# Experts of the first layer on pairs of samples, and a new order of a step in the transformer layers

## The chip, the cores and the metric

The kernel runs on one core of a Trainium2 chip. Time is device time in microseconds (us), from the start to the end of one execution. The kernel before took 1374.28 us in the median of 3 runs (1372.86 to 1377.78). The engines are TensorE (PE, with PEld for its weight loads), VectorE (DVE), ScalarE (ACT), GpSimd (POOL) and SyncE (SP), which here only issues transfers.

## The reference, cut to what matters

Sixteen samples of 256 tokens with 128 features pass four sub-layers, each behind a modulated layer norm and each added back through a gate row. The two that the change touches are the second and the third:

```python
def _L0_ffn_ref(x, ...):            # H = 128, D = 512, E = 8 experts, all of them on every token
    q, k, v = x @ Wq + bq, x @ Wk + bk, x @ Wv + bv
    attn = softmax(einsum('bqh,bkh->bqk', q, k) * scale)
    x = x + (einsum('bqk,bkh->bqh', attn, v) @ Wo + bo)
    gates = softmax(x @ Wg + bg)                       # one weight per token and expert
    hmid = relu(einsum('bsh,ehd->bsed', x, W1) + b1)
    eout = einsum('bsed,edh->bseh', hmid, W2) + b2
    return x + einsum('bse,bseh->bsh', gates, eout)

def _L1_attn_ref(x, ...):           # two transformer layers, 2 heads of 64
    for i in range(2):
        xl = ln(x); q, k, v = ...; q, k = rotary(q, k)
        x = x + softmax(q k^T / 8) v @ wo
        hid = ln(x) @ w1 + b1                          # 128 -> 512
        x = x + (hid * sigmoid(1.702 * hid)) @ w2
```

## The kernel before, in words

Everything stays on the chip: `X` holds all samples, tokens on the partitions. Four stages follow one another, A (retention), B (attention and eight dense experts, `_L0_ffn_ref`), C (the two transformer layers) and D (routed experts). Each stage is a software pipeline over samples. In step i every engine works on samples i, i-1, i-2 and so on, each at another point of its way, in an order that is written out by hand. Semaphores are the only link between engines, and each engine takes its instructions strictly in order.

**Stage B.** A step has 16 slots `k`. In each slot TensorE does two of the 32 hidden blocks of one sample's experts: for each block a first product (W1, 128 hidden units for 256 tokens) and, three slots later, the second one (W2). A product is three matmuls (`product`, lines 263 to 265), since both operands are split into a high and a low part: high by high, low by high, high by low. Between the slots' products stand the small operations of the attention of younger samples. The hidden blocks take this way: TensorE writes a bank (4 or 5 in turn), ScalarE reads it twice through Relu, to `r_b` (line 818) and rounded to `hi_b` (line 819), and VectorE subtracts to get `lo_b` (line 909). W1 of slot k waits for ScalarE's slot k-2, as only two banks take hidden blocks.

The gates belong to tokens, which lie along the columns of the experts' output. So TensorE spreads each gate column over 128 partitions by a transpose (line 682, four of them for two experts, in bank 1), VectorE copies that bank to `G_b` (line 841), multiplies the expert's output by it (line 844), and GpSimd adds it to the sum `sT` (line 926). When a sample's eight experts are through, TensorE transposes the sum back (line 340), VectorE multiplies by the gate row (line 595) and GpSimd adds to `X` (line 600).

**Stage C.** A step of the transformer layers runs on TensorE in this order: scores of sample i-3 (line 1004), attention times values of i-4 (1016), queries and keys (1027) and values (1032) of i-2, output projection of i-4 (1040), transposes of i-5 (335), hidden products of i-6 into banks 1 and 2 (`product`), second projection of i-7 (1071), transposes of the probabilities of i-3 (1081), transposes of i-1 (335). ScalarE's order is: `atc` of i-4 (1100), four exponentials of i-3 (1109), the copy of the values of i-2 (1116), `h2T` and its rounding of i-5 (1123, 1127), eight activations of the hidden blocks of i-6 (1137, 1138), two copies of the transposed probabilities of i-3 (1145, 1148), `hT` of i-1 (1155). VectorE's order begins with the row maxima of i-3 (1171) and their negation (1176). Up to step 14 VectorE and GpSimd also prepare the input of stage C (`modulate_dve`, `modulate_pool`); in the steps of the second layer VectorE also does `gate_z` (line 1250).

## Time and profile before

| what | value |
|---|---|
| median of 3 runs | 1374.28 us |
| the profiled execution, its own time | 1369.27 us |
| its span | 1367.1 us |
| TensorE busy | 1225.8 us, 90% |
| VectorE busy | 1037.2 us, 76% |
| ScalarE busy | 999.8 us, 73% |
| GpSimd busy | 512.3 us, 37% |
| mean granted TensorE clock | 0.963 |

The span is what lies between the first and the last instruction; the own time is 2.2 us more. The busy time of TensorE counts overlapping matmuls once, and the end of a matmul is modelled, so the pace of matmuls is read from the distance of their starts and not from their durations. Stage B runs from about 180 to 681 us and stage C from about 681 to 1020 us.

### The profile page before, as it was taken

What the parts mean: (1) busy time and instruction counts of PE and PEld (TensorE: products, weight loads), DVE (VectorE), ACT (ScalarE), POOL (GpSimd) and SP (SyncE); (2) the same over time, 40 slices, a digit from 0 to 9 for tenths busy, and PEclk for the clock granted to TensorE, in tenths of its full rate; (3) what the DMA queues carried; (4) which work ended last, traced back from release to release, by engine and by line L of the source; (5) the groups of instructions that cost most, each with busy time, mean ns of one, the idle gap of its engine ahead of it and who ended that gap; (6) DMA issues with size and microseconds to landing.
All of it is one profiled execution on the core that took longest, in us unless ns stands there. A gap on an engine that the chain in (4) does not pass through costs nothing.

```text
span 1367.1 us, 31453 instructions
## 1 busy us (share of the span) xinstructions
PE 1225.8 (90%) x9376; PEld 1077.2 (79%) x9376; DVE 1037.2 (76%) x3073; ACT 999.8 (73%) x2787; POOL 512.3 (37%) x741
## 2 busy tenths in 40 slices
PE   4999859999999999999868889999966999899997
PEld 3888739999999999999746778887854666678886
DVE  4778556777777777767678899988867888677775
ACT  1444439999989999999737778887864998556665
POOL 1455413432223232323353432222227652245555
PEclk8999969999999999999979999999997999999999
DMA  7000020000000000000000000000000000000001
GB/s 283 6 8 8 9 118 1 3 4 4 4 2 2 2 2 2 2 5 3 7 22 17 12 13 1 1 7 8 6 17 24 19 19 1 1 13 13 24 14 30
DMA packets 23643, 25.21 MB, mean 18 GB/s; under 512 B 2016, under 2 KB 22496, under 8 KB 23152
## 3 DMA queue, kind: packets, MB, share of 16 engines
q1 hardware_dynamic: 23536, 23.91, 5.4%
q8 instruction: 52, 0.85, 0.3%
q14 instruction: 55, 0.45, 0.1%
HBM read 21.70 MB, written 2.20 MB: 17 GB/s over the span
## 4 chain that ended last, share of the span: by engine, by line
PE 31%; DVE 11%; issue 6%; ACT 5%; POOL 1%; DVEq 0%; DMA 0%; POOLq 0%; ACTq 0%
PE bank L263 5%; PE bank L1071 4%; PE bank L264 4%; PE bank L265 4%; PE bank L1440 4%; DVE w_d L1567 2%; PE bank L1004 2%; PE bank L1016 2%; DVE st L290 1%; PE bank L1027 1%; PE bank L1081 1%; DVE xn L327 1%; PE bank L335 1%; ACT w_a L1458 1%; DVE w_d L1171 1%
## 5 line engine op out<-in xcount | busy, mean ns | idle before, releaser
L818 ACT ACTIVATE w_ab<-bank,pb 128x256 f32<-128x256 f32 x512 | 259.2, 506 | 16.1 <-PE bank L265 14.3
L909 DVE TENSOR_TENSOR lo_b<-w_ab,hi_b 128x512 fp32r<-128x512 f32 x256 | 185.4, 724 | 109.8 <-ACT hi_b L819 106.8
L819 ACT ACTIVATE hi_b<-bank,pb 128x256 fp32r<-128x256 f32 x512 | 261.9, 511 | 0.0
L926 POOL TENSOR_TENSOR sT<-sT,w_b 128x256 f32<-128x256 f32 x112 | 103.4, 923 | 260.2 <-DVE w_b L844 260.0
L263 PE MATMUL bank<-xp_hi,w_hi 128*128 128x256 f32 x512 | 166.8, 326 | 6.6 <-ACT hi_b L819 6.0
L263 PE MATMUL bank<-hi_b,w_hi 128*128 128x256 f32 x512 | 143.3, 280 | 0.3 <-DVE lo_b L909 0.3
L265 PE MATMUL bank<-xp_hi,w_lo 128*128 128x256 f32 x512 | 143.0, 279 | 0.0
L265 PE MATMUL bank<-hi_b,w_lo 128*128 128x256 f32 x512 | 142.9, 279 | 0.0
L264 PE MATMUL bank<-lo_b,w_hi 128*128 128x256 f32 x512 | 142.9, 279 | 0.0
L264 PE MATMUL bank<-xp_lo,w_hi 128*128 128x256 f32 x512 | 142.9, 279 | 0.0
L311 POOL TENSOR_TENSOR ve<-mv,epsilons 128x2 f32<-128x2 f32 x128 | 34.1, 267 | 230.4 <-DVE mv L294 230.2
L1778 POOL TENSOR_TENSOR w_a<-w_a 128x512 f32<-128x512 f32 x64 | 83.1, 1299 | 86.4 <-ACT w_a L1529 86.0
L263 PEld LDWEIGHTS bank<-xp_hi,w_hi 128*128 128x128 f32 x512 | 96.4, 188 | 12.2 <-ACT hi_b L819 10.6
L264 PEld LDWEIGHTS bank<-xp_lo,w_hi 128*128 128x128 f32 x512 | 96.7, 189 | 1.5
L335 PE MATMUL bank<-pm,xn 128*128 128x128 f32 x256 | 51.0, 290 | 51.6 <-DVE xn L327 37.3
L263 PEld LDWEIGHTS bank<-hi_b,w_hi 128*128 128x128 f32 x512 | 96.0, 188 | 0.5 <-DVE lo_b L909 0.5
L265 PEld LDWEIGHTS bank<-hi_b,w_lo 128*128 128x128 f32 x512 | 96.1, 188 | 0.0
L265 PEld LDWEIGHTS bank<-xp_hi,w_lo 128*128 128x128 f32 x512 | 96.1, 188 | 0.0
L264 PEld LDWEIGHTS bank<-lo_b,w_hi 128*128 128x128 f32 x512 | 96.0, 187 | 0.0
L314 POOL TENSOR_TENSOR rs<-ve,nhalf 128x2 f32<-128x2 f32 x128 | 91.5, 715 | 10.0
L1513 ACT ACTIVATE w_a<-bank 128x512 f32<-128x512 f32 x72 | 43.1, 598 | 65.7 <-PE bank L265 64.8
L1440 PEld LDWEIGHTS bank<-pd,w_e 128*128 128x128 f32 x576 | 76.1, 193 | 6.5 <-issue 0.4
(244 smaller groups left out, 3632.9 us busy)
## 6 DMA issues: line engine op xcount, KB each, us to landing
pw<-in_pw SPq DMA_DIRECT2D x1, 4096.0 KB, 14.7
gate<-modrow SPq DMA_DIRECT2D x64, 64.0 KB, 2.9
modb<-modrow SPq DMA_DIRECT2D x32, 128.0 KB, 2.9
X<-in_x SPq DMA_DIRECT2D x4, 512.0 KB, 10.9
out<-X SPq DMA_DIRECT2D x8, 256.0 KB, 2.8
pd<-in_pd SPq DMA_DIRECT2D x1, 1993.0 KB, 10.0
pa<-in_pa SPq DMA_DIRECT2D x1, 1921.5 KB, 10.3
pc<-in_pc SPq DMA_DIRECT2D x2, 773.5 KB, 5.1
```

Source lines behind the costliest of these rows:

```text
L263: nc.tensor.matmul(out, w_hi, x_hi, start=start, stop=False)
L264: nc.tensor.matmul(out, w_hi, x_lo, start=False, stop=False)
L265: return nc.tensor.matmul(out, w_lo, x_hi, start=False, stop=stop)
L314: nc.gpsimd.tensor_tensor(out=rs[k][:, p, :], in0=(msq[k] if rms else ve[k])[:, p, :], in1=nhalf[:, 0:NT], op=ALU.pow).then_inc(L["rs"], 1)
L335: ins = nc.tensor.transpose(bank[:, t * 128:(t + 1) * 128], xn[k][:, p, t, :], ident)
L818: nc.scalar.activation(r_b[:, k % 2, x], src, ACT.Relu, bias=bias)
L819: ins = nc.scalar.activation(hi_b[:, k % 4, x], src, ACT.Relu, bias=bias)
L909: nc.vector.tensor_tensor(out=lo_b[:, k % 4, :], in0=r_b[:, k % 2, :], in1=hi_b[:, k % 4, :].bitcast(fp32), op=ALU.subtract).then_inc(SB[" ...
L926: nc.gpsimd.tensor_tensor(out=sT[:, p, :], in0=sT[:, p, :], in1=gated_b[:, e % 2, :], op=ALU.add).then_inc(SB["s"], 1)
L1071: ins = nc.tensor.matmul(banks[7][:, t * 128:(t + 1) * 128], gl[:, c, t * 128:(t + 1) * 128], w2, start=(c == 0), stop=(c == 3))
L1440: ins = nc.tensor.matmul(banks[4 + q][:, t * 128:(t + 1) * 128], hidd[:, q, t * 128:(t + 1) * 128], w2D[:, e, :], start=True, stop=True)
L1778: nc.gpsimd.tensor_tensor(out=summed[:, m % 2, :, :], in0=summed[:, m % 2, :, :], in1=scaled[:, k % 2, :, :], op=ALU.add).then_inc(SF["acc ...
```

## The change

In stage B the experts now take two samples together. A matmul of a product has 512 columns (two samples of 256 tokens) and not 256; a slot has one hidden block for both samples. The hidden blocks use three banks (1, 4 and 5), which is possible since bank 1 no longer takes the gates. ScalarE's Relus have 512 columns. The gates of a sample are transposed once (line 692 after, 16 rows), copied out by ScalarE, stored to device memory (`gates`), and read back by SyncE as rows spread over all 128 partitions, two transfers of 128 KB for each expert of a pair. The pair's experts begin in step 4, one step later than a single sample's did. The loop is written out in full and no longer a loop of the engines. In stage C the maxima are taken negated (one instruction less), VectorE does `norm_apply` of i-5 first and both `norm_stats` earlier, ScalarE copies the values ahead of the exponentials, and the hidden products go to bank 2 first.

```diff
-        SLOTS = E0 * CH // 2
+        PAIRS = B // 2
+        CHUNKS = E0 * CH
+        SLOTS_S = CHUNKS // 2
+        W2_BEHIND, GATED_BEHIND = 3, 4
+        h_banks = [banks[k] for k in (1, 4, 5)]
+        def chunk_at(i, k, behind):
+            g = (i - 4) * SLOTS_S + k - behind
+            return divmod(g, CHUNKS) if 0 <= g < PAIRS * CHUNKS else (None, None)
...
         def pe_b(pe):
-                    if k % 4 == 0 and chunks_slot(s, k, 4):
-                        for e in range(2):
-                            for t in range(NT):
-                                src = gates_b[:, p, t, 2 * q + e:2 * q + e + 1].to_broadcast([128, 128])
-                                ins = nc.tensor.transpose(banks[1][:, e * T + t * 128:e * T + (t + 1) * 128], src, ident)
-                        ins.then_inc(SB["ge_mm"], 1)
+                    if k == 1 and r is not None:
+                        pe.wait_ge(LB["h"], LB.n("h", i))
+                        pe.wait_ge(SB["gt"], SB.n("gt", r * 3 + 3))
+                        nc.tensor.transpose(banks[0][0:NT * E0, 0:128], gates_b[:, r % 2, :], ident)\
+                            .then_inc(SB["gT_mm"], 1)
...
-                        pe.wait_ge(SB["r"], SB.n("r", m_ * SLOTS + k - 1))
-                        for c in range(2):
-                            w = slice((2 * k + c) * 128, (2 * k + c + 1) * 128)
-                            ins = product(banks[4 + k % 2][:, c * T:(c + 1) * T], w1_hi[:, w], w1_lo[:, w],
-                                          xp_hi[:, p3, :], xp_lo[:, p3, :], True, True)
+                        pe.wait_ge(SBP["r"], SBP.n("r", m * CHUNKS + c - 2))
+                        w = slice(c * 128, (c + 1) * 128)
+                        product(h_banks[(m * CHUNKS + c) % 3][:, :], w1_hi[:, w], w1_lo[:, w],
+                                xp_hi[:, m % 2, :, :].rearrange("p a n -> p (a n)"),
+                                xp_lo[:, m % 2, :, :].rearrange("p a n -> p (a n)"), True, True)\
+                            .then_inc(SBP["h"], 1)
...
         def act_b(act):
-                        for c in range(2):
-                            nc.scalar.activation(r_b[:, k % 2, x], src, ACT.Relu, bias=bias)
-                            ins = nc.scalar.activation(hi_b[:, k % 4, x], src, ACT.Relu, bias=bias)
+                        nc.scalar.activation(r_b[:, g % 3, :], h_banks[g % 3][:, :], ACT.Relu, bias=bias)
+                        nc.scalar.activation(hi_b[:, c % 4, :], h_banks[g % 3][:, :], ACT.Relu, bias=bias)\
+                            .then_inc(SBP["r"], 1)
...
         def dve_b(dve):
-                            nc.vector.tensor_copy(G_b, banks[1][:, :]).then_inc(SB["ge"], 1)
...
+                        dve.wait_ge(g_in[e % 2], (m * E0 + e) // 2 * 32 + 32)
+                        nc.vector.scalar_tensor_tensor(out=gated_b[:, e % 2, :], in0=banks[6 + e % 2][:, :],
+                                                       scalar=b2B[:, e:e + 1], in1=G_b[:, e % 2, :],
+                                                       op0=ALU.add, op1=ALU.mult).then_inc(SBP["gd"], 1)
...
         def sp_b(sp):
+            def load_gates(m, e):
+                for p in range(2):
+                    sp.wait_ge(g_stored[p], (m + 1) * 16)
+                sp.wait_ge(SBP["gd"], SBP.n("gd", m * E0 + e - 1))
+                for p in range(2):
+                    row = gscratch_d[2 * m + p:2 * m + p + 1, e * T:(e + 1) * T].rearrange("a n -> (a n)")
+                    sp.dma_start(G_b[:, e % 2, p * T:(p + 1) * T], row.partition_broadcast(128)).then_inc(g_in[e % 2], 16)
...
         def pe_c(pe):
-                    for j in range(2):
+                    for j in (1, 0):
...
         def dve_c(dve):
+                if s.live(5):
+                    norm_apply(dve, L2, 1, s.b(5), s.p(5), Z, row=s.row(5))
                 if s.live(3):
-                        nc.vector.reduce_max(tiny_c[:, 0, h * NT:(h + 1) * NT],
-                    nc.vector.tensor_scalar(tiny_c[:, 1, :], tiny_c[:, 0, :], -1.0, None, ALU.mult)\
+                        nc.vector.tensor_reduce(top_c[:, s.p(3), h * NT:(h + 1) * NT],
+                                                banks[3 + h][:, :].rearrange("p (t n) -> p t n", t=NT), AX, ALU.max,
+                                                negate=True).then_inc(S["mx"], 1)
```

TensorE in stage B, in a step of the main part: before, the four gate transposes (line 682) and the output projection (700) between two products:

```order
L264 MATMUL bank<-lo_b,w_hi 128x256
L265 MATMUL bank<-hi_b,w_lo 128x256
L682 MATMUL bank<-pm,w_b 128x128 x4
L700 MATMUL bank<-w_ab,pb 128x256
L263 MATMUL bank<-xp_hi,w_hi 128x256
L264 MATMUL bank<-xp_lo,w_hi 128x256
```

and after the change, the new gate transpose (692) and the queries and keys (698) between two products:

```order
L268 MATMUL bank<-xp_hi,w_hi 128x512
L269 MATMUL bank<-xp_lo,w_hi 128x512
L270 MATMUL bank<-xp_hi,w_lo 128x512
L268 MATMUL bank<-hi_b,w_hi 128x512
L269 MATMUL bank<-lo_b,w_hi 128x512
L270 MATMUL bank<-hi_b,w_lo 128x512
L692 MATMUL bank<-pm,w_b 16x128
L698 MATMUL bank<-hT,pb 128x256 x2
```

The group of four gate transposes, which stood in four slots of a step, is gone; one transpose of 16 rows per sample has come, and the products are half as many and twice as wide.

ScalarE in stage C, from `atc` of one step to the exponentials or `h2T`. Before:

```order
L1100 ACTIVATE w_a<-bank,pc 128x256
L1109 ACTIVATE w_a,w_d<-bank,w_d 128x256 x4
L1116 ACTIVATE vt<-bank 128x2x128
L1123 ACTIVATE h2T<-bank,pc 128x256
L1127 ACTIVATE h_hi_c<-h2T 128x256
```

and after the change (1151 is `atc`, 1157 the values, 1166 the exponentials, 1174 `h2T`):

```order
L1151 ACTIVATE w_a<-bank,pc 128x256
L1157 ACTIVATE vt<-bank 128x2x128
L1166 ACTIVATE w_a,w_d<-bank,w_d 128x256 x4
L1174 ACTIVATE h2T<-bank,pc 128x256
L1178 ACTIVATE h_hi_c<-h2T 128x256
```

The copy of the values has moved ahead of the four exponentials; all that follows on ScalarE stands as it did.

## Rows read from the trace of the kernel before

**Rows 1.** Stretches: length, busy PE, PEld, DVE, ACT, POOL (instructions), PEclk, DMA, GB/s.

```profile
181.00:203.00 22.00, 13.94 (x45) 9.95 (x45) 11.60 (x37) 10.15 (x25) 1.78 (x4) 0.60 0.47 184
...
203.00:677.00 474.00, 466.79 (x3763) 456.38 (x3761) 354.39 (x778) 434.70 (x1183) 150.36 (x172) 1.00 0.01 3
```

**Rows 2.** Line 263 of stage B: count, ns min/median/max, first and last start.

```profile
L263 PE MATMUL bank<-xp_hi,w_hi x512: 276/280/469, 203.6 to 672.7; 128*128 128x256 f32 x171
...
L263 PE MATMUL bank<-hi_b,w_hi x512: 276/280/383, 208.9 to 676.5; 128*128 128x256 f32 x171
```

**Rows 3.** TensorE in stage B, in order of time: start, duration, line.

```profile
503.03 0.60 PE L682 MATMUL bank<-pm,w_b 128*128 128x128 f32 x4
...
503.59 0.28 PE L264 MATMUL bank<-xp_lo,w_hi 128*128 128x256 f32 x1
...
509.08 0.28 PE L263 MATMUL bank<-hi_b,w_hi 128*128 128x256 f32 x1
...
510.73 0.28 PE L265 MATMUL bank<-hi_b,w_lo 128*128 128x256 f32 x1
...
513.13 1.02 PE L705 MATMUL bank<-qk 128*128 128x256 f32 x4
...
514.11 0.28 PE L264 MATMUL bank<-xp_lo,w_hi 128*128 128x256 f32 x1
```

**Rows 4.** TensorE in stage D, products with 512 columns.

```profile
1245.12 0.40 PE L264 MATMUL bank<-h_lo,w_hi 128*128 128x512 f32 x1
...
1246.05 0.39 PE L265 MATMUL bank<-h_hi,w_lo 128*128 128x512 f32 x1
```

**Rows 5.** Waits in stage B: us in total, times, longest.

```profile
PEld bank L263 <- ACT hi_b L819: 10.6, 28, 0.6
...
PE bank L263 <- ACT hi_b L819: 6.0, 19, 0.4
```

**Rows 6.** ScalarE in stage D, an activation of 512 columns and the next.

```profile
1245.78 0.60 ACT L1513 ACTIVATE w_a<-bank 128x512 f32<-128x512 f32 x1 [2.02 <-PE bank L265]
...
1246.28 0.88 ACT L1529 ACTIVATE w_a<-bank,w_d 128x128 f32<-128x128 f32 x3
```

**Rows 7.** TensorE in the first steps of stage B: queries and keys of two samples.

```profile
195.79 1.91 PE L695 MATMUL bank<-hT,pb 128*128 128x256 f32 x4
...
206.28 0.59 PE L695 MATMUL bank<-hT,pb 128*128 128x256 f32 x2
```

**Rows 8.** Transfers, 200 to 700 us: count, KB, us to landing.

```profile
gate<-modrow SPq DMA_DIRECT2D x14, 64.0 KB, 2.9
...
modb<-modrow SPq DMA_DIRECT2D x6, 128.0 KB, 3.0
```

**Rows 9.** Chain that ended last, stage C: second projection, once a step.

```profile
748.66 1.80 PE bank L1071 x16
...
811.93 1.80 PE bank L1071 x16
...
830.41 1.78 PE bank L1071 x16
...
892.44 1.78 PE bank L1071 x16
...
978.88 1.79 PE bank L1071 x16
```

**Rows 10.** Two steps of stage C without modulation or gate row, in order of time.

```profile
836.03 0.47 ACT L1109 ACTIVATE w_a<-bank,w_d 128x256 f32<-128x256 f32 x1
...
836.27 0.61 PE L1032 MATMUL bank<-pc,hT 128*128 128x128 f32 x4
...
842.38 0.66 ACT L1148 ACTIVATE w_a<-bank 128x512 f32<-128x512 f32 x1
...
843.15 1.09 PE L1016 MATMUL bank<-w_a,vt 128*64 128x256 f32 x8
```

**Rows 11.** Engines in six steps of stage C with modulation.

```profile
748.66:811.93 63.27, 55.38 (x411) 45.22 (x410) 56.22 (x236) 47.46 (x139) 24.89 (x48) 1.00 0.05 13
```

More of the change, by code:

```diff
@@ L728, in step @@
-                    if k == 13 and a is not None:
+                    if k == 7 and pair_done(i) is not None:
+                        f = pair_done(i)
+                        pe.wait_ge(SBP["s"], SBP.n("s", f * E0 + E0))
+                        pe.wait_ge(LB["h"], LB.n("h", i))
+                        pe.wait_ge(SB["gT"], SB.n("gT", i - 2))
+                        for c in range(2 * NT):
+                            ins = nc.tensor.transpose(banks[0][:, c * 128:(c + 1) * 128],
+                                                      summed_b[f % 2][:, c * 128:(c + 1) * 128], ident)
+                        ins.then_inc(SBP["fs"], 1)
@@ L729, in step @@
+                    if k == 8 and o is not None:
+                        pe.wait_ge(SB["v"], SB.n("v", o + 2))
+                        pe.wait_ge(SB["at"], SB.n("at", o + 1))
+                        nc.tensor.matmul(banks[2][:, 0:T], col(PACK_B, pb, "wo"), at_b, start=True, stop=True)\
+                            .then_inc(SB["wo"], 1)
+                    if k == 10 and a is not None:
                         pe.wait_ge(SB["p"], SB.n("p", a * NT + NT))
@@ new lines, in step @@
+                    if k == 13 and a is not None:
+                        pe.wait_ge(SB["pt"], SB.n("pt", a + 1))
+                        pe.wait_ge(SB["xp"], SB.n("xp", a))
+                        pe.wait_ge(SB["v"], SB.n("v", a + 1))
+                        for c in range(NT):
+                            ins = nc.tensor.matmul(banks[2][:, 0:T], vt[:, 0, c, 0:128], PT_b[:, c, :],
+                                                   start=(c == 0), stop=(c == 1))
+                        ins.then_inc(SB["av"], 1)
@@ L773, in step @@
+            for i in range(B + LAG_B):
+                step(i)
+        def act_b(act):
+            def step(i):
+                n, a, o, r = sample(i), sample(i - 1), sample(i - 2), sample(i - 3)
+                if i == 1:
                     split_act(act, pw[:, NW:2 * NW], w2_hi, NW, SPLIT_BLOCKS)
-                for k in range(SLOTS):
-                    if k == 3 and a is not None:
+                for k in range(SLOTS_S):
+                    if k == 1 and a is not None:
                         act.wait_ge(SB["qk_mm"], SB.n("qk_mm", a + 1))
@@ L920, in step @@
+            for i in range(B + LAG_B):
+                step(i)
+        def pool_b(pool):
+            def step(i):
+                n = sample(i)
+                for k in range(SLOTS_S):
+                    m, c = chunk_at(i, k, GATED_BEHIND)
+                    if m is not None and c % CH == CH - 1:
+                        e = c // CH
+                        pool.wait_ge(SBP["gd"], SBP.n("gd", m * E0 + e + 1))
                         if e == 0:
-                            pool.wait_ge(SB["fs"], SB.n("fs", b - 1))
@@ new lines, in step @@
+                    if k == 6 and n is not None:
+                        norm_rstd(pool, LB, 0, n, n % 2)
+                    if k == 9 and pair_done(i) is not None:
+                        f = pair_done(i)
+                        pool.wait_ge(SBP["y"], SBP.n("y", f + 1))
+                        nc.gpsimd.tensor_tensor(out=X[:, 2 * f:2 * f + 2, :, :], in0=X[:, 2 * f:2 * f + 2, :, :],
+                                                in1=yt[:, :, :, :], op=ALU.add).then_inc(SBP["x"], 1)
+            for i in range(B + LAG_B):
+                step(i)
```

414 lines of the change are left out of this document (197 added, 217 removed).

## The prediction

> **What bounds the kernel now.** I read the busy times by stretch first. From 203 to 677 us, in the part of stage B with experts, TensorE is busy for 466.8 of 474 us at full granted clock, ScalarE for 434.7, VectorE for 354.4 and GpSimd for 150.4 [rows 1]. So stage B is TensorE's, with ScalarE close behind. Then the waits of that stretch: the only ones of size that TensorE has are for ScalarE's `hi_b` (line 819), 10.6 us on the weight load and 6.0 us on the matmul, partly the same moments [rows 5]. The first product begins at 203.6 and the last group at 676.5 us, 512 matmuls in each of six groups, 3072 in all [rows 2], so this part takes 473 us. Then the order of time on TensorE, for the pace: from 509.08 to 510.73 there are 14 starts, 0.118 us each [rows 3]. Products are 3072 x 0.118 = 362 us of the 473.
>
> In stage C the chain of waits gives the length of a step by the start of line 1071: (811.93 - 748.66) / 6 = 10.55 us in steps with modulation, (892.44 - 830.41) / 7 = 8.86 in those without it, (978.88 - 892.44) / 9 = 9.60 in those with the gate row [rows 9]. In the 8.86 ones TensorE has no wait that shows; in the 10.55 ones VectorE is busy for 56.2 / 6 = 9.4 us a step [rows 11].
>
> **Stage B, part by part.** The sum is made against the profiled execution's 1369.27 us.
>
> Wider products: half as many matmuls, with 512 columns. Stage D has such products already, and their pace is (1246.05 - 1245.12) / 4 = 0.2325 us [rows 4]. 1536 x 0.2325 = 357 us, against 362: -5. This is the smallest part of the gain, as a matmul here costs its columns and nearly nothing besides.
>
> A page speaks for far more. The Trainium skill ("TensorE: Matmul & The Clock Gate", Back-to-back issue gap) gives about 131 ns as the sustained distance of matmuls with 512 columns. By it the products would take 1536 x 0.131 = 201 us and the kernel would gain 161 us; the trace's 0.2325 us for the same form disagrees, and the sum goes by the trace.
>
> Gates: the group of four transposes (line 682) moves what follows it from 2 x 0.118 to 503.59 - 503.03 + 0.118 = 0.68 us, which is 0.44 us for the group [rows 3]. There are 16 x 4 = 64 groups: -28.2. The one transpose per sample that comes instead is a quarter of a group, 16 x 0.11 = +1.8. VectorE loses its copies of bank 1 as well, which is off the path.
>
> Waits for ScalarE: they end if ScalarE has room. A slot has about 1.40 us of products (six matmuls of 0.2325). ScalarE's two Relus of 512 columns take about 0.50 us each, by the distance from line 1513 to the next instruction [rows 6], so 1.0 in a slot, where it was busy for 434.7 of 474 us before [rows 1]. With three banks it also gets a slot more. The waits are between 6.0 (matmul alone) and 16.6 us (both rows added) [rows 5]; I take -9, nearer to the ones on the matmul, since a wait of the weight load alone is often hidden. If the cover were gone, these 9 us stay.
>
> A step more ahead of the experts: the pair needs both samples. The extra step is a light one; queries and keys of two samples lie 206.28 - 195.79 = 10.5 us apart there [rows 7]. The attention times values, which stood behind the first product, now stands ahead of it: +1.2. Together +11.7. In return one sample's set of small operations is done there and no longer between products: three of the kind of line 705, each 514.11 - 513.13 + 0.118 - 0.236 = 0.86 us, and four and a half of 0.44 [rows 3], -4.6.
>
> The clock bears on this. From 181 to 203 us the mean granted clock is 0.60, so part of the light steps ran at 1.2 and not 2.4 GHz, after TensorE had waited for the end of stage A [rows 1]. If the extra step ran wholly at 1.2 GHz, its 4.6 us of TensorE work would double: up to 4.6 us more. The Trainium skill ("TensorE: Matmul & The Clock Gate", Part 1: The HAM clock gate) says that the clock is held low by default and that activity releases it; by that a light step more is a risk for its neighbours too, and the trace's 0.60 agrees. I leave the clock out of the forecast and in the range.
>
> The end of the stage: the last gating, the add, the transposes and the add to `X` have twice the columns, one after the other: the gating +0.2, the add +0.6, transposes +0.2, gate row +0.3, add to `X` +0.5: +1.8, an estimate from one such operation with 512 instead of 256 columns.
>
> The transfers: 128 for the gates, 128 KB each, hidden. The present ones of that size land 3.0 us after issue [rows 8]. Those of expert e are issued when expert e-2 is gated and are used two experts, so eight slots, later. A sample's part of stage B comes out as 362/16 = 22.3 us of products plus about 5 of other work, so eight slots are 13.7 us. At the start of a pair a store and a load stand in a row, about 6 us and the copies before them 2, in six slots of 10 us. VectorE waits for the transfer in its queue, with `lo_b` of later blocks behind it, on which TensorE's second products wait; so a late gate would stall TensorE.
>
> Stage B: -5 - 28.2 + 1.8 - 9 + 11.7 - 4.6 + 1.8 = -31.5 us.
>
> **Stage C.** Here the new order of ScalarE costs something. Its exponentials began at 836.03. They now stand behind the copy of the values, which needs line 1032, begun at 836.27 with 0.61 us to its end [rows 10]: copy at about 836.94. All that ScalarE does afterwards comes 836.94 - 836.03 = 0.91 us later, up to the second copy of the probabilities (line 1148). That one ended at 842.38 + 0.66 = 843.04, and TensorE's line 1016, which needs it, began at 843.15 [rows 10]: only 0.11 us of slack. So line 1016 waits 0.80 us. The wait closes a loop (1016, 1027, 1032, values, exponentials, `h2T`, hidden activations, copies, 1016) and so it comes in every step: 8.86 + 0.80 = 9.66 us, a floor for every full step.
>
> What the new order gives: the negation and its wait are gone, `norm_apply` of i-5 no longer holds line 335, and the first hidden product no longer waits for VectorE's queries and keys. In the steps with modulation VectorE's 9.4 us of work fall by about 0.2 with the negation and fit in 9.66. So: about 7 such steps x (9.66 - 10.55) = -6.2; some 5 steps of filling before them gain about 2; 8 steps without modulation x 0.80 = +6.4; 9 with the gate row x 0.06 = +0.5; 2 at the end +1.6. Stage C: +0.3 us. Its bounds are -18 (no loop at all, below) and +8 (no gain in the modulated steps).
>
> Sum: -31.5 + 0.3 = -31.2, so 1338.1 us against the 1369.27 of the profiled execution. The median of the runs before is 5.0 us above that execution, and I add the same: 1343 us.
>
> **The rivals.**
> First, stage C gains: ScalarE has a gap elsewhere that takes up the 0.91 us. For it: ScalarE is busy for less than the whole step even in the modulated ones, 47.5 of 63.3 us [rows 11]. Against it: idle time ahead of line 1100 lies outside the loop above and can't be used. Then modulated steps go to VectorE's 9.2 us (7 x 1.35 = 9.5), gate row steps to 8.9 (9 x 0.7 = 6.3), filling 2: -18 instead of +0.3, and 1325 us.
> Second, stage B gives less: the extra step runs at the low clock (+4.6) and the waits on ScalarE stay in another form (+9), because `exp` and the copies now stand at other slots. For it: TensorE takes a step's small operations in strict order, so one late result stops the products. Against it: ScalarE would be loaded to 16 x 1.0 and some 4 us for the rest, 20 of 27 us. 1343 + 13.6 = 1357 us.
> Third, slower: the gate transfers are late. A buffer of gates is filled again only when expert e-2 is gated, so two experts cannot take less than one landing and about 1.5 us for issue and gating. This decides once a landing takes over 13.7 - 1.5 = 12.2 us; there are 32 pairs of experts, so at 13.2 us the 31 us are gone and at 14 us the kernel takes 1343 + 32 x 1.8 = 1401 us. For it: 128 transfers of 128 KB, 16 MB, come through a queue that had carried little. Against it: 3.0 us at 128 KB [rows 8], and twice this still leaves half.
> Fourth, the products at the page's pace: 1343 - 156 = 1187 us, against rows 4.
>
> **How the numbers follow.** Chances: forecast 0.58, first rival 0.20, second 0.16, third 0.05, fourth 0.01. The forecast's own range is 1331 to 1352. The range for 8 in 10 reaches to the first and to the second rival: 1323 to 1359. A measurement of this kernel can tell about 0.5%, 7 us, from no change. Forecast, first, fourth and nearly all of the second rival are faster by more: 0.92. The rest of the second is within it, with a mild form of the third: 0.04. Slower: 0.04.
>
> **What would show it.** In the profile after: distances of 0.2325 us between the products of stage B; a sample's share of a pair's experts at 27 to 28 us, against 30; hardly a wait of TensorE for `hi_b`; the first product near 215 us and the last near 645; landings of `G_b` near 3 us and no wait of VectorE for them. In stage C steps of 9.6 to 9.8 us throughout, with a wait of line 1016's successor for the copies of the probabilities. Wrong would be: steps of 8.9 in stage C (first rival), VectorE waiting for `G_b`, or products of stage B further apart than 0.24.

## The result, and the profile after

The changed kernel takes 1358.93 us (median of 5 runs, 1357.39 to 1360.87), the kernel before 1372.86 us beside it. The ratio is 0.990, with an interval of 0.987 to 0.993: faster by 1.0%. I had forecast 1343 us, a gain of 31 us, and 14 came; 1358.93 lies just inside the upper end of the range.

The profiled execution after took 1360.87 us, with a span of 1359.0 us, 8.1 us less than before. First the stretches of stage B: length, busy time of TensorE, its weight loads, VectorE, ScalarE and GpSimd with their instructions, granted clock, DMA share and GB/s. 185.5 to 226 are the light steps, 203 to 640 is mostly the part with experts.

```profile
185.50:226.00 40.50, 28.43 (x82) 19.54 (x82) 17.30 (x61) 14.80 (x39) 5.32 (x9) 0.54 0.25 97
203.00:640.00 437.00, 429.52 (x1943) 348.16 (x1943) 304.82 (x628) 361.39 (x676) 135.42 (x101) 0.97 0.21 41
```

Then the products of the experts: the two kinds of line 268 in stage B with their first and last start, nine distances of products in order of time, the longest waits of ScalarE there, and the gate transfers.

```profile
L268 PE MATMUL bank<-xp_hi,w_hi x256: 392/402/775, 226.0 to 650.5; 128*128 128x512 f32 x128
...
L268 PE MATMUL bank<-hi_b,w_hi x256: 392/399/497, 234.7 to 653.4; 128*128 128x512 f32 x128
```
```profile
499.87 0.40 PE L268 MATMUL bank<-xp_hi,w_hi 128*128 128x512 f32 x1
...
501.97 0.40 PE L268 MATMUL bank<-hi_b,w_hi 128*128 128x512 f32 x1
```
```profile
ACT w_ab L841 <- PE bank L270: 32.2, 49, 1.0
```
```profile
G_b<-gates SPq DMA_DIRECT2D x128, 128.0 KB, 4.0
```

The reader sees: (501.97 - 499.87) / 9 = 0.233 us from product to product, as [rows 4] had it; the first product at 226.0 where [rows 2] has 203.6, the last group at 653.4 instead of 676.5; TensorE's waits for `hi_b` of [rows 5] are gone, and ScalarE's longest waits are for TensorE. So the part with experts fell from 473 to about 428 us.

The span, cut at TensorE's starts (first transposes of stage B; first product; last product; first queries of stage C; last matmul of the second projection), differs thus:

| stretch | before | after | difference | forecast |
|---|---|---|---|---|
| up to the first transposes of stage B | 180.83 | 185.65 | +4.8 | 0 |
| light steps, to the first product | 22.75 | 40.33 | +17.6 | +11.7 |
| part with experts | 473.1 | 427.9 | -45.2 | -45.0 |
| end of stage B | 14.1 | 15.1 | +0.9 | +1.8 |
| stage C | 329.4 | 343.2 | +13.8 | +0.3 |
| stage D and output | 346.9 | 346.8 | -0.1 | 0 |
| sum | 1367.1 | 1359.0 | -8.1 | -31.2 |

The first 4.8 us aren't the change's. Stage A is the same in both. The granted clock has a low stretch of 3.4 us near 40 us in the trace after and in nearly every later one, and none in the trace before. The kernel with stage C alone changed, which is the kernel before in stages A and B, has that stretch and its first transposes at 184.95 us; the one with ScalarE's order undone, which has the changed stage B, lacks it and has them at 180.94. So two terms are left: the light steps, 5.9 us more than forecast, and stage C, 13.5 us more. The part with experts agrees with its forecast, in part by luck, as the experiments show.

### The profile page after: what moved, and what is told of

Read it like the earlier page. It is cut to its first block, busy times and chain, and to the rows that moved or that the text cites. A ratio compares the mean times of both kernels' runs of the same rounds, so it can differ in the third digit from the quotient of the medians.

```text
span 1359.0 us, 26007 instructions
## 1 busy us (share of the span) xinstructions
PE 1206.0 (89%) x7600; PEld 982.4 (72%) x7600; DVE 994.1 (73%) x2890; ACT 935.5 (69%) x2291; POOL 516.1 (38%) x669
## 4 chain that ended last, share of the span: by engine, by line
PE 62%; ACT 14%; DVE 12%; issue 9%; POOL 2%; DMA 1%; DVEq 0%; ACTq 0%; POOLq 0%
PE bank L268 11%; PE bank L269 11%; PE bank L270 11%; PE bank L1487 4%; ACT w_a L1166 4%; PE bank L1078 2%; PE bank L1067 2%; ACT w_a L1189 2%; ACT w_a L1188 2%; DVE w_d L1614 2%; ACT w_a L1505 1%; PE bank L704 1%; DVE xn L332 1%; PE bank L751 1%; PE bank L465 1%
## 5 line engine op out<-in xcount | busy, mean ns | idle before, releaser
L841 ACT ACTIVATE w_ab<-bank,pb 128x512 f32<-128x512 f32 x256 | 176.6, 690 | 49.5 <-PE bank L270 32.2
L951 POOL TENSOR_TENSOR summed_b<-summed_b,w_b 128x512 f32<-128x512 f32 x56 | 97.4, 1740 | 217.5 <-DVE w_b L924 217.5
L842 ACT ACTIVATE hi_b<-bank,pb 128x512 fp32r<-128x512 f32 x256 | 174.9, 683 | 0.0
L268 PE MATMUL bank<-xp_hi,w_hi 128*128 128x512 f32 x256 | 117.5, 459 | 0.0
L269 PE MATMUL bank<-xp_lo,w_hi 128*128 128x512 f32 x256 | 102.0, 398 | 0.0
L270 PE MATMUL bank<-xp_hi,w_lo 128*128 128x512 f32 x256 | 101.7, 397 | 0.0
L268 PE MATMUL bank<-hi_b,w_hi 128*128 128x512 f32 x256 | 101.7, 397 | 0.0
L269 PE MATMUL bank<-lo_b,w_hi 128*128 128x512 f32 x256 | 100.8, 394 | 0.0
L270 PE MATMUL bank<-hi_b,w_lo 128*128 128x512 f32 x256 | 100.7, 393 | 0.0
L340 PE MATMUL bank<-pm,xn 128*128 128x128 f32 x256 | 51.8, 294 | 48.6 <-DVE xn L332 32.8
L1487 PE MATMUL bank<-pd,w_e 128*128 128x128 f32 x576 | 77.3, 278 | 0.2 <-ACT w_a L1576 0.2
## 6 DMA issues: line engine op xcount, KB each, us to landing
pw<-in_pw SPq DMA_DIRECT2D x1, 4096.0 KB, 15.1
pa<-in_pa SPq DMA_DIRECT2D x1, 1921.5 KB, 10.4
```

The lines of the kernel that those rows point to most:

```text
L268: nc.tensor.matmul(out, w_hi, x_hi, start=start, stop=False)
L269: nc.tensor.matmul(out, w_hi, x_lo, start=False, stop=False)
L270: return nc.tensor.matmul(out, w_lo, x_hi, start=False, stop=stop)
L340: ins = nc.tensor.transpose(bank[:, t * 128:(t + 1) * 128], xn[k][:, p, t, :], ident)
L841: nc.scalar.activation(r_b[:, g % 3, :], h_banks[g % 3][:, :], ACT.Relu, bias=bias)
L842: nc.scalar.activation(hi_b[:, c % 4, :], h_banks[g % 3][:, :], ACT.Relu, bias=bias)\
```

## Experiments

Theory 1: stage C's new orders cost what the trace shows, and TensorE's low clock makes the light steps long. Rivals: stage C is long because stage B hands it other buffers and another start; and the light steps are long by their own chain of waits. Four kernels first.

**Stage C undone** (the old stage C behind the new stage B), and **stage C alone** (the new stage C behind the old stage B):

> The changed stage B with stage C exactly as before. Theory 1 (the new order of stage C costs, by ScalarE's copy of the values ahead of its exponentials): stage C, from its first queries and keys to its last second projection, goes back from 341 to 328 us, its unmodulated steps from 9.73 to 8.86 us, and the kernel is 14 us faster than the changed one, near 1345 us. Rival (stage C only suffers from what stage B leaves behind, such as the clock at its start): the steps stay at 9.7 us or the first five stay as long as in the changed kernel, and the total stays within 5 us of 1359.

> The kernel before with only the change of stage C. Theory 1: unmodulated steps of 9.73 us and a stage C 8 to 14 us longer, so 1380 to 1387 us. Rival (the two halves of the change only hurt each other): within 3 us of the kernel before.

Measured: stage C undone 1347.8 us (ratio 0.980, 0.976 to 0.985), stage C alone 1388.0 us (1.009, 1.006 to 1.011). In the traces stage C takes 331.0 and 345.1 us, whichever stage B stands ahead of it. The rival falls: the new order inside stage C costs 12.2 us behind the new stage B and 15.7 behind the old one (traces), and the change would have been better without it.

**ScalarE's order undone** in the changed kernel:

```diff
 # ScalarE in stage C, in words
-    values copied (vt), then exponentials
+    exponentials, then values copied (vt)
```

> The changed kernel with one thing undone: in stage C ScalarE does its four exponentials ahead of the copy of the values again; VectorE's new order, the negated maxima and TensorE's order of the two banks stay. Theory 1 (the copy's place closes the loop): unmodulated steps return to about 8.9 us, the five filling steps are about 7 us shorter together, and the kernel is at 1345 us or, if VectorE's new order then shows its worth in the modulated steps (9.7 to 9.3 us), a few us below the version with all of stage C undone. Rival (VectorE's order is the cause): steps stay near 9.7 us and nothing is gained.

Measured: 1351.9 us (0.983, 0.979 to 0.987), stage C 335.0 us. Steps without modulation are 9.37 us, between the old 8.86 and the new 9.73. So more than ScalarE's order was at fault; I return to this below.

**Spare work in the light steps:** matmuls into a bank that nothing reads, 20 at the start of stage B and 13 in each of three light steps:

```diff
+def spare(count):
+    for _ in range(count):
+        nc.tensor.matmul(banks[6][:, 0:256], ident, pb[:, 0:256], start=True, stop=True)
...
+if i == 0:
+    pe.wait_ge(SA["os"], SA.n("os", B))
+    spare(20)
...
 if k == 1 and a is not None:
+    if i <= 3:
+        spare(3)
     pe.wait_ge(LB["h"], LB.n("h", a + 1))
...
```

> The changed kernel with spare matmuls of TensorE (results unused, into a bank that nobody reads then) in the gaps of the light steps 0 to 3 of stage B. Theory (the extra light step costs more than it did because the granted clock stays at 1.2 GHz through all of them): the clock rises to 2.4 GHz before the first product, light steps fall from 13.2 to about 10 us, and the first product comes 5 to 10 us earlier after the end of stage A; total down by as much and by the 3 us that the first products lose at the low clock. Rival (the light steps are a chain of waits of VectorE and ScalarE, whatever TensorE's clock): the clock rises and the steps stay at 12 us or more.

Measured: 1357.2 us (0.987, 0.983 to 0.991), against 1358.9; the medians alone tell nothing. The trace does: from the first transposes to the first product 36.0 us instead of 40.3 (4.3 us, where 5 to 10 were expected), at full clock from 171 us on until the end of stage B, except for one stretch of 3.4 us behind the first product. Each spare matmul runs as two instructions of 0.22 us, so 0.44 us and not the 0.24 that the next expectations count with, and 13 in a step are 5.7 us of TensorE's time and take back part of the gain.

**Lighter spare work** (20 at the start, 7 a step), with stage C undone:

> Changed stage B, old stage C, and spare TensorE matmuls into an unused bank at the start of stage B (20) and in the first light steps (1, 3, 2 and 1 at four places, 7 a step where an earlier kernel had 13). Theory (the low clock costs the light steps, spare work itself costs 0.24 us each): from the first transposes of stage B to the first product 34 to 36 us instead of 40.4, full clock throughout, kernel about 1342 to 1344 us, the fastest so far. Rival (7 a step are too few to keep the clock): parts of the light steps at low clock, 38 to 40 us, kernel 1346 to 1348 us.

Measured: 1342.4 us (0.975, 0.972 to 0.978), against 1347.8 for stage C undone; first transposes to first product 32.4 us, less than the 34 to 36 expected. The same stretch as the first row above, in this kernel and in the last one below (10 at the start, 7 a step):

```profile
189.60:222.00 32.40, 26.23 (x124) 20.12 (x123) 17.26 (x60) 14.69 (x38) 4.87 (x9) 0.95 0.31 122
```
```profile
185.50:217.80 32.30, 24.98 (x126) 19.29 (x124) 17.28 (x61) 14.67 (x38) 5.03 (x9) 1.00 0.30 122
```

The granted clock, third from the end, goes from the 0.54 of the changed kernel to 0.95 and 1.00, and with 42 and 44 matmul instructions more (those at the start lie ahead of this stretch) TensorE is busy for less time: 26.2 and 25.0 instead of 28.4 us. The stretch is 8 us shorter. The 20 matmuls at the start ran at the low clock and held the first transposes until 189.6 us; with 10 of them they come at 185.7, as without. The steps of the changed kernel and of the last one, by the starts of queries and keys:

```profile
187.10 2.07 PE L698 MATMUL bank<-hT,pb 128*128 128x256 f32 x4 [0.79 <-ACT hT L832]
...
201.77 2.08 PE L698 MATMUL bank<-hT,pb 128*128 128x256 f32 x4 [0.66 <-ACT hT L832]
...
215.03 2.00 PE L698 MATMUL bank<-hT,pb 128*128 128x256 f32 x4
```
```profile
186.90 1.13 PE L707 MATMUL bank<-hT,pb 128*128 128x256 f32 x4 [0.36 <-ACT hT L847]
...
199.08 1.13 PE L707 MATMUL bank<-hT,pb 128*128 128x256 f32 x4 [0.37 <-ACT hT L847]
...
209.44 1.03 PE L707 MATMUL bank<-hT,pb 128*128 128x256 f32 x4
```

The same four matmuls take 2.07 us at 1.2 GHz and 1.13 us at 2.4 GHz, and the steps are 14.7 and 13.3 us against 12.2 and 10.4 us.

**Spare work in the kernel before** (10 at the start, 7 in each of its light steps) asks whether the low clock cost as much there, in which case it would explain no difference:

> The kernel before with spare TensorE matmuls at the start of stage B (10) and in its first three steps (7 a step). Theory (the low clock costs here too, but over two steps and not three): the first product 2 to 5 us earlier after the first transposes than the 22.75 us of before, kernel 1369 to 1373 us against 1374 us. Rival 1 (no more than the spare work costs, since only part of these steps was at the low clock): within 1 us of before. Rival 2 (it gains the 8 us that it gained in the changed kernel, so the clock explains no difference between the two): 1366 us.

Measured: ratio 0.9973 (0.9952 to 0.9995). The first product comes 20.3 us after the first transposes, instead of 22.75: 2.5 us. So the low clock cost a net 2.5 us before and 8.0 us after, and the 5.5 us between them are nearly the 5.9 us that the term of the light steps missed. The 2.5 us are good to about 1 us, since the same light steps took 21.75 us in the kernel with stage C alone changed. With the clock held in both, the extra step costs 32.3 - 20.3 = 12.0 us, which is what I had priced it at (11.7).

**Gate transfers:** only the first four of 128. The kernel leaves out the gates of all later experts, and its result is wrong for them.

```diff
-for p in range(2):
+for p in range(2 if m == 0 and e < 2 else 0):
     row = gscratch_d[2 * m + p:2 * m + p + 1, e * T:(e + 1) * T]
```

> The changed kernel with only the first four of the 128 gate transfers; all later experts use the gates of the first pair, so this part of the result is left out. Theory (the transfers are hidden): the part with experts takes 428 us as before, kernel within 1 us of 1358. Rival (124 transfers of 128 KB slow something through waits or shared memory ports): the part with experts gets shorter by 4 us or more.

Measured: 1363.2 us (0.992, 0.990 to 0.993), not faster (within 1 us of 1358 was expected; the 4 us are not in the part with experts); a sample's share of the experts is 27.1 to 27.5 us with and without them, and the part with experts 427.8 us. The transfers are hidden. The third rival had its condition at a landing of 12.2 us, and 4.0 us is a third of it.

**What the part with experts hides.** Its -45.2 us hold a loss that no term of the prediction has. Just behind the first product of the changed kernel, on GpSimd, VectorE and TensorE:

```profile
226.94 3.12 POOL L1909 TENSOR_SCALAR pd<-pd 128x1152 f32<-128x1152 f32 x1
226.95 2.90 DVE L914 TENSOR_TENSOR w_b<-w_b 128x16 f32<-128x16 f32 x1
...
230.00 0.27 PE L692 MATMUL bank<-pm,w_b 128*16 128x128 f32 x1 [2.40 <-DVE w_b L914]
```

Line 914 makes the gates of one sample, 16 elements for each partition. In dve_undone, described below, it starts 0.13 us ahead of GpSimd's instruction and not 0.01 behind it:

```profile
227.02 0.18 DVE L914 TENSOR_TENSOR w_b<-w_b 128x16 f32<-128x16 f32 x1
```

There it takes 0.18 us. In the changed kernel it takes 2.90 us and ends when GpSimd's is about to end, and TensorE's transpose of the gates (line 692) waits for it. GpSimd's instruction halves weights for stage D (`halve_weights`, in step 4). In the kernel before it ran from 237.94 us, in the middle of the products: there it stretched one `lo_b` to 2.30 us, and TensorE was busy all the while. Now the gates stand beside it. Over the traces with the changed stage B, the part with experts takes 425.8 to 428.0 us where line 914 is held, and 424.1 to 424.5 us in the six where it is not and a `lo_b` is stretched instead. The 425.8 are those of stage C undone, where the clock is full from 228.4 us on; in the changed kernel it is low once more behind the wait, from 231.3 to 234.7 us. So about 3.5 us of the changed kernel are this wait and the low clock behind it. No kernel without `halve_weights` at this place was run.

**Stage C in single edits.** All of these have the changed stage B. They form a ladder: the old stage C; the negation folded into the reduction of the maxima, with two turns of their buffer (**neg_only**); and on that, each of the new orders by itself.

```diff
 # neg_only, on the old stage C
-nc.vector.reduce_max(tiny_c[:, 0, ...], banks[3 + h][...], axis=AX)
-dve.wait_ge(S["mx"], S.n("mx", b * 2 + 2))
-dve.wait_ge(S["ex"], S.n("ex", b * 4))
-nc.vector.tensor_scalar(tiny_c[:, 1, :], tiny_c[:, 0, :], -1.0, None, ALU.mult)
+nc.vector.tensor_reduce(top_c[:, s.p(3), ...], banks[3 + h][...], AX, ALU.max, negate=True)
+dve.wait_ge(S["ex"], S.n("ex", (b - 1) * 4))      # ahead of the maxima
...
 # neg_only, on ScalarE
-act.wait_ge(S["nm"], S.n("nm", b + 1))
+act.wait_ge(S["mx"], S.n("mx", b * 2 + h + 1))    # for each head
...
 # apply5, on neg_only: norm_apply(i-5) goes from behind the maxima to ahead of them
 # halves, on neg_only: TensorE, ScalarE and VectorE
-for j in range(2):
+for j in (1, 0):
 # tail_order, on neg_only: norm_apply(i-1) behind norm_stats(i-4), norm_stats(i) behind h2_lo
 # values_first, on tail_order: ScalarE copies vt ahead of the exponentials
```

> Changed stage B and the old stage C, in which only the negation of the maxima is folded into the reduction (maxima in two turns of a buffer, the exponentials wait for them head by head); every order is the old one. Theory 1 (VectorE's work sets the steps with modulation, the ScalarE loop the others): steps with modulation 10.0 to 10.4 us instead of 10.5, the others unchanged at 8.85 and 9.7, kernel 1 to 3 us below the 1347.8 us of the kernel with the whole of stage C undone. Rival (the negation lies in VectorE's idle time everywhere): all steps as with stage C undone, 1348 us.

> As the kernel with the folded negation alone (1335 us), and of the new orders only this: VectorE normalizes the sample of i-5 ahead of the maxima of i-3. Theory 1 (this normalization delays the maxima, and with them exponentials, copies and TensorE; it is the costly part of VectorE's new order, which cost 17.5 us with everything else): steps without modulation 9.2 to 9.4 us instead of 8.72, stage C 12 to 17 us longer, kernel 1347 to 1352 us. Rival (TensorE's transposes for i-5 come early and this gains or costs nothing): within 2 us of 1335.

> As the kernel with the folded negation alone, and of the new orders only this: TensorE, ScalarE and VectorE take the second half of the hidden layer first, into the bank of the values. Theory (TensorE then waits there for ScalarE's copy of the values, which with the old order of ScalarE comes after the exponentials): up to 0.6 us a step, kernel 1340 to 1352 us. Rival (the copy is done by then): 1335 us, steps of 8.72 us.

> As the kernel with the folded negation alone, and of the new orders only VectorE's at the end of a step: the normalization of i-1 behind the statistics of i-4, the statistics of i ahead of the second half of the step. Theory (these stand where VectorE has room): steps of 8.72 us, kernel 1333 to 1338 us. Rival (the later normalization of i-1 delays TensorE's last transposes and so the next step's first work): 0.3 us a step and more, 1341 us or above.

> The changed kernel with VectorE's old order of a step in stage C (normalizations, statistics and the gate row where they were; the folded negation, the order of the hidden halves and ScalarE's new order stay). Theory 1 (the loop over TensorE's values, ScalarE's copy, exponentials and copies of probabilities sets the steps without modulation, whatever VectorE does): 8 steps of 9.7 us there, kernel 1355 to 1361 us. Rival (it takes both new orders; VectorE's new order gives 0.5 us of the 0.87, as the kernel with ScalarE's order undone still has 9.37 us): steps of 9.2 to 9.4 us, kernel 1350 to 1355 us.

> Changed stage B; stage C with the folded negation and VectorE's new order at the end of a step (1328 us), and of the other new orders only ScalarE's: values copied ahead of the exponentials. Theory (the loop of the prediction stands by itself: exponentials behind the values, copies of the probabilities late, TensorE waits for them): steps without modulation 9.5 to 9.8 us instead of 8.72, and so all 25 full steps, kernel 1345 to 1353 us. Rival (it is the order of the hidden halves, 9.37 us a step by itself, that made the loop; without it ScalarE has room): steps of 8.7 to 9.0, kernel 1328 to 1336 us.

Measured, with stage C's parts from TensorE's starts in the traces (filling up to the first second projection; then the mean of 7 steps with modulation, 8 without, 9 with the gate row):

| stage C | ratio (interval) | filling | mod. | unmod. | gate row | stage C |
|---|---|---|---|---|---|---|
| old | 0.980 (0.976 to 0.985) | 47.3 | 10.56 | 8.86 | 9.64 | 331.0 |
| neg_only | 0.971 (0.970 to 0.973) | 44.4 | 10.01 | 8.72 | 9.07 | 317.5 |
| apply5 | 0.978 (0.975 to 0.981) | 47.4 | 10.82 | 8.72 | 9.24 | 327.8 |
| halves | 0.981 (0.979 to 0.984) | 45.2 | 10.32 | 9.36 | 9.52 | 329.3 |
| tail_order | 0.967 (0.965 to 0.970) | 45.5 | 9.31 | 8.72 | 8.86 | 311.1 |
| all of VectorE's and halves (ScalarE's undone) | 0.983 (0.979 to 0.987) | 48.6 | 10.54 | 9.37 | 9.55 | 335.0 |
| ScalarE's and halves (dve_undone) | 0.989 (0.987 to 0.991) | 49.0 | 9.87 | 9.71 | 9.85 | 339.0 |
| values_first | 0.988 (0.985 to 0.992) | 51.9 | 9.98 | 9.70 | 9.85 | 341.4 |
| the change as it is | 0.990 (0.987 to 0.993) | 53.9 | 10.01 | 9.73 | 9.83 | 343.2 |

The medians are 1335.0 us for neg_only, 1342.5 for apply5, 1347.5 for halves, 1328.1 for tail_order, 1357.7 for dve_undone and 1360.3 for values_first. Four of these six expectations missed: neg_only and tail_order came out some 10 and 5 us faster than expected; apply5 left the steps without modulation at 8.72 us, where 9.2 to 9.4 were expected, and lost its 10.3 us in the filling and the modulated steps; values_first lost 7 us more than expected, though its steps are at 9.7.

So the change held two edits that gain, the folded negation (13.5 us of stage C) and VectorE's order at the end of a step (6.4), and three that lose when each is added by itself: the normalization of i-5 first (10.3), the order of the halves (11.8), ScalarE's values first (30.3, on tail_order). They don't add: with the values first, the halves in the new order cost nothing that shows, and everything ends at the same 9.7 us.

That floor is the loop of the prediction. In the changed kernel, one step without modulation on ScalarE and TensorE (start, duration, instruction, and in brackets the idle time and what ended it):

```profile
845.52 0.66 ACT L1199 ACTIVATE w_a<-bank 128x512 f32<-128x512 f32 x1
...
846.28 1.09 PE L1067 MATMUL bank<-w_a,vt 128*64 128x256 f32 x8 [0.69 <-ACT w_a L1199]
...
848.27 0.61 PE L1083 MATMUL bank<-pc,hT 128*128 128x128 f32 x4
...
848.91 0.38 ACT L1157 ACTIVATE vt<-bank 128x256 f32<-128x256 f32 x1 [1.03 <-PE bank L1083]
...
849.19 0.47 ACT L1166 ACTIVATE w_a<-bank,w_d 128x256 f32<-128x256 f32 x1
```

TensorE stands 0.69 us until the second copy of the probabilities ends; ScalarE stands 1.03 us until the values are there, and its exponentials begin only then. In [rows 10] TensorE found that copy done. values_first shows the same in its 8 steps, without the new halves and without the normalization of i-5 ahead (waits: us in total, times, longest):

```profile
PE bank L1067 <- ACT w_a L1199: 5.5, 8, 0.7
```

The halves are another wait, in the kernel with them alone. With ScalarE's old order the copy of the values stands behind the exponentials, and the first hidden product now wants their bank:

```profile
812.23 0.40 ACT L1167 ACTIVATE vt<-bank 128x256 f32<-128x256 f32 x1
...
812.73 0.36 PE L268 MATMUL bank<-h_hi_c,w_hi_c 128*128 128x256 f32 x1 [0.56 <-issue]
```

The wait is put down to "issue", for which the profile shows no releaser; the copy ends at 812.63, and the product starts 0.1 us later. In neg_only the product with the other bank started at 808.28, before the copy of the values at 808.42. In one step of the filling of this kernel the profile names the copy itself:

```profile
PE bank L268 <- ACT vt L1167: 0.8, 1, 0.8
```

Either order alone costs, and together they still cost.

The negation acts through ScalarE's wait for the maxima. Over the 7 steps with modulation, of old, neg_only and tail_order:

```profile
ACT w_a L1159 <- DVE w_d L1226: 11.6, 7, 1.8
```
```profile
ACT w_a L1160 <- DVE w_d L1222: 5.4, 7, 1.0
```
```profile
ACT w_a L1160 <- DVE w_d L1222: 0.7, 2, 0.4
```

The engines in the same steps, in the same order:

```profile
714.22:788.12 73.90, 64.52 (x479) 52.78 (x477) 65.86 (x274) 55.38 (x163) 29.17 (x56) 1.00 0.05 13
```
```profile
712.96:783.00 70.04, 63.15 (x478) 52.35 (x477) 63.79 (x267) 55.56 (x163) 29.09 (x56) 1.00 0.05 13
```
```profile
714.56:779.73 65.17, 62.24 (x479) 52.29 (x477) 62.91 (x267) 55.44 (x163) 33.83 (x56) 1.00 0.05 14
```

VectorE's work falls by 2.1 us over 7 steps with the negation, its busy time by 0.30 us a step, and the step by 0.55. The edit does four things: the negation's instruction is gone, and so are its wait for the maxima and its wait for the exponentials of the sample before; and the exponentials of a head no longer wait for the other head's maxima. ScalarE's wait for VectorE fell by 6.2 us over the 7 steps; which of the four gives how much wasn't run. With the end order too, VectorE is busy for 62.9 of 65.2 us and sets these steps. Its idle time went from 8.0 to 2.3 us. In the steps without modulation TensorE is busy all the time at 8.72.

**Together.** Spare work (10 and 7 a step) with neg_only, and with tail_order:

> Changed stage B; in stage C only the folded negation, every order the old one; spare TensorE matmuls at the start of stage B (10) and in the first light steps (7 a step). Theory (the two gains lie in different stages and add): from the first transposes of stage B to the first product about 32 to 33 us instead of 41, stage C 317.5 us, kernel 1325 to 1329 us, below the 1335 us with the negation alone and the 1342 us with spare work alone. Rival (one gain hides the other, or the next low stretch moves to another place): 1331 to 1335 us.

> Changed stage B with spare work in the light steps; stage C with the folded negation and VectorE's new order at the end of a step. Theory (gains of different places add: 1326 us with spare work and the negation, and 6.4 us shorter stage C): stage C 311 us, kernel 1318 to 1322 us. Rival (part is given back where the stages meet): 1323 to 1327 us.

Measured: 1326.1 us (0.965, 0.964 to 0.967) and 1317.8 us (0.958, 0.955 to 0.961). The gains of different places add. The last kernel beats the one before by 4.2% and the changed one by 1 - 0.9576/0.9899 = 3.3%.

**The seam of stages B and C.** TensorE waits there 10 us for the first normalization of stage C, and the granted clock falls again. 40 spare matmuls, then 22:

> As best2, and 40 spare TensorE matmuls behind the last sum transposes of stage B, in the 10.6 us in which TensorE waits for the first normalization of stage C. Theory (the low clock of 20 us after this gap slows the filling of stage C, in which TensorE is busy about half): the granted clock stays full there, first queries to first second projection 2 to 4 us shorter than best2's, kernel 2 to 4 us below best2. Rival (VectorE and ScalarE set the filling, or spare work delays the first transposes): no difference, or slower by up to 1 us.

> As best2 (1317.8 us), and 22 spare matmuls of 0.44 us each, 9.7 us, behind the last sum transposes of stage B. Theory (in the kernel with 40 of them the filling of stage C took 44.8 us against 45.2 in best2, though the clock was low for 10 us of it and not 14; VectorE and ScalarE set the filling): the first queries of stage C come when they come in best2, 440 us after the first product, filling 44.5 to 45.2 us, kernel within 2 us of best2, no gain worth keeping. Rival (clock held from the first queries on): filling 42 to 44 us, kernel 2 to 4 us below best2.

The 40 took too long, since I had reckoned 0.24 us for each:

```profile
L737 PE MATMUL bank<-pb,pm x80: 379/379/634, 648.3 to 667.0; 128*128 128x256 f32 x80
```

Eighty instructions from 648.3 to 667.0, where TensorE would have waited until about 659 (656.3 in the kernel without them, whose first product comes 3.0 us earlier): stage C's first queries come 447.7 us after the first product and not 440.0, and the kernel takes 1325.3 us (0.963, 0.960 to 0.966). With 22 it takes 1319.9 us (0.959, 0.956 to 0.962): the low stretch of 20.5 us at the seam is gone from the trace, the filling takes 44.4 us instead of 45.2, and the time is that of the kernel without them. The low clock at the seam costs under 1 us: TensorE's busy time in the filling falls from 36.5 to 33.6 us without it and the filling by 0.8, so most of what TensorE saves there turns into waits.

## Why the prediction was wrong

- **Products** (-5), **gate transposes** (-28.2 + 1.8), **waits for ScalarE** (-9) and **small operations moved** (-4.6): as a sum -45.2 measured for -45.0, and partly by luck: the measured sum holds the 3.5 us of the held VectorE instruction and the low clock behind it, so the terms together gave some 3.5 us more than I had counted. Steps of the experts come every 27.07 and 27.50 us, within the forecast 27 to 28. The waits for `hi_b` are gone. The terms weren't measured one by one. The distance of 131 ns in the Trainium skill ("TensorE: Matmul & The Clock Gate", Back-to-back issue gap) isn't borne out by this kernel's 0.233 us.
- **The gate transfers**: hidden, as forecast. They land in 4.0 and not 3.0 us, a size that I had wrong and that decides nothing; no wait of VectorE for them stands in the list of waits.
- **The extra light step** (+11.7): this step failed. It was mis-sized, +17.6, because I took the clock for a bound of the range instead of a term of the sum. I had also priced it for the extra step alone, at 4.6 us. But [rows 1] show 0.60 for the stretch as a whole: the light steps were low from 175 to 199 us before, and in the changed kernel they are low in one piece from 166 to 221 us, so nearly all of the three ran at 1.2 GHz. With spare work they take 32.3 us at full clock, without it 40.3. The step itself was priced right (12.0 with the clock held in both kernels); the clock was left out. The Trainium skill ("TensorE: Matmul & The Clock Gate", Part 1: The HAM clock gate) has the clock released by activity; by that rule spare work in the waits shortens these steps, and the trace agrees with 0.54 going to 1.00.
- **End of stage B** (+1.8): +0.9, the right size.
- **Stage C, the loop** (8 x 0.80 = +6.4, 9.66 us a step): right. 9.73 us measured, +7.0 in all, with the wait of 0.69 us at the place named, and seen by itself in values_first.
- **Stage C, steps with modulation** (-6.2): failed in size. 10.01 us and -3.6. I let them fall to the floor of 9.66, and they stay 0.35 us above it. The normalization of i-5 ahead of the maxima isn't the cause: values_first, without it, has 9.98, and dve_undone, with all of VectorE's old order, 9.87. What holds these steps stays open. **Gate row steps** (+0.5): 9.83 instead of 9.66, +2.1; 0.10 us above the 9.73 of the steps without modulation.
- **Stage C, filling** (-2): failed, with the wrong sign: +6.6. No row stood behind it. Filling steps have the same loop, they are few and unhidden, and values_first alone takes it from 45.5 to 51.9 us. The end of stage C (+1.6) came out at +2.1.
- **What I didn't see in stage C:** the folded negation I cost at 0.2 us in the modulated steps and nothing elsewhere. It gives 13.5 us over the stage. I had listed two edits among the gains that are losses when added by themselves: the normalization of i-5 ahead of the maxima (10.3 us) and the hidden product that no longer waits for VectorE's queries and keys (the order of the halves, 11.8), which then waits for the copy of the values. Against the negation's gain, the new orders together lose 25.7 us (343.2 - 317.5), where my terms, from the loop alone, had them cost 8.5. Both were too small, the losses by more.
- **The second rival** comes nearest in time, 1357 us, but for the wrong half of its reasons: the extra step at the low clock, yes; waits for ScalarE in stage B that stay, no. Its 9 us came from stage C instead.

## What to carry to other kernels

Price a light stretch at the clock that its own row shows, and ask whether the change makes it longer: a step added to such a stretch pays the low clock and keeps its neighbours in it. When a change is a bundle of orders, follow each edit's loop for itself and undo them singly; here two of five edits gave 20 us of stage C and the others took back more. And an instruction as small as a negation, when it and its wait stand between the maxima and the exponentials, is worth its place in the chain and not its duration.

## What the runs showed of the hardware

- A spare matmul of float32 with 256 columns runs as two instructions 0.22 us apart at full clock, 0.44 us in all, while the products of the same width, whose operands are rounded and split (fp32r), start every 0.118 us [rows 3]: about 3.7 times as long.
- A run of spare work can shorten a stretch in which TensorE is already the busiest: 7 matmuls a step, 3.1 us of work, gave 8 us net over three steps, since the same four matmuls take 1.13 instead of 2.07 us.
- In the kernel before, the same spare work in two light steps gave 2.5 us, though the granted clock went from 0.61 to 1.00 there too: the same rise of the clock can be worth very different times. Which part of that comes from two steps instead of three wasn't taken apart.
- The gate transfers of 128 KB land in 4.0 us, and taking 124 of the 128 away left the others at 3.9. With 16 MB of them more in the queue, the 128 KB transfers of [rows 8] landed in 2.9 us instead of 3.0. So the 4.0 us belong to the kind of transfer and not to the load on the queue.
- A VectorE instruction of 16 elements for each partition took 0.18 us where it began just ahead of a GpSimd instruction of 3.12 us, and 2.90 us where it began just behind it.
